# Folding the persistent values into the output matrix in a windowed attention kernel

### Which function is being tuned?

```python
h = rmsnorm(layernorm(x), gamma)
q, k, v = jnp.split(h @ w_qkv, 3, axis=-1)          # 16 heads of 64
q, k, v = (fold(q), fold(k), fold(v))               # windows of 128 tokens
k = jnp.concatenate([pmk, k], axis=3)               # pm_k: 16 heads x 16 x 64
v = jnp.concatenate([pmv, v], axis=3)               # pm_v: 16 heads x 16 x 64
sim = jnp.einsum('bwhid,bwhjd->bwhij', q, k) * scale
attn = jax.nn.softmax(jnp.where(mask, sim, -jnp.inf), axis=-1)
out = jnp.einsum('bwhij,bwhjd->bwhid', attn, v)
return out.transpose(0, 1, 3, 2, 4).reshape(B, Sp, 1024) @ w_out
```

### What was edited?

The persistent values are multiplied with their rows of `w_out` once, ahead of the first group: the block-diagonal values are transposed (`turn_pmv`), and `fold_pmv` forms `pmw`, which for each group of eight heads has 128 rows (head, persistent key) and 256 columns. `pmw` is split into a high and a low part. In the loop the addition of the persistent part into `pvb` is gone. GpSimd's packing multiplies with the reciprocal of the row sum in place of one, and the reciprocal is computed for this ahead of the normalisation (`inverse`). The transposed persistent probabilities enter the projection as two more terms of its sum (`project`). Their transposes stand later in TensorE's order and in `USES`, that of the last half behind the projection of the first window, and four of them are kept in place of two.

```diff
@@ -82,10 +82,10 @@
         with ExitStack() as place:
             raw = place.enter_context(nc.sbuf_tensor("raw", [P, LO * D], F32))
         with ExitStack() as place:
-            wout_h, wout_l, pmv_h, pmv_l, oT_l, pmT_l = (
+            wout_h, wout_l, pmw_h, pmw_l, oT_l, pmT_l = (
                 place.enter_context(nc.sbuf_tensor(name, shape, F32R)) for name, shape in (
-                    ("wout_h", [P, CH, D]), ("wout_l", [P, CH, D]), ("pmv_h", [P, 2, 8 * DH]),
-                    ("pmv_l", [P, 2, 8 * DH]), ("oT_l", [P, CH, P]), ("pmT_l", [P, 2, P])))
+                    ("wout_h", [P, CH, D]), ("wout_l", [P, CH, D]), ("pmw_h", [P, 2, D]),
+                    ("pmw_l", [P, 2, D]), ("oT_l", [P, CH, P]), ("pmT_l", [P, 4, P])))
         upw_h = shared("upw_h", [P, LO, D], F16)
         upw_l = shared("upw_l", [P, LO, D], F16)
         unscale = shared("unscale", [P, W * NI], F32)
...
@@ -266,9 +268,9 @@
 
             USES = ([(f"qk{m}", "A") for m in range(4)] + [("wo1", "D")]
                     + [(f"qk{m}", "A") for m in range(4, 8)] + [(f"v{m}", "A") for m in range(4)]
-                    + [("tab0", "D"), ("pm0", "D"), ("sc0", "A"), ("sc1", "A"), ("pm1", "D"), ("sc2", "A"),
-                       ("sc3", "A"), ("tab1", "D"), ("pm2", "D"), ("oT0", "D"), ("oT1", "D"), ("zT0", "D"), ("zT1", "D"),
-                       ("pm3", "D"), ("wo0", "D")])
+                    + [("tab0", "D"), ("sc0", "A"), ("pm0", "D"), ("sc1", "A"), ("sc2", "A"), ("pm1", "D"),
+                       ("sc3", "A"), ("tab1", "D"), ("oT0", "D"), ("oT1", "D"), ("zT0", "D"), ("zT1", "D"), ("pm2", "D"),
+                       ("wo0", "D"), ("pm3", "D")])
             NU = len(USES)
             UI = {name: n for n, (name, _) in enumerate(USES)}
             NA = sum(e == "A" for _, e in USES)
...
                             roots(i + 1)
                         pool.wait_ge(exp_done, NG * i + 2 * half + 2)
+                        pool.wait_ge(rcp, 4 * i + half + 1)
                         if half >= 2:
                             pool.wait_ge(aux_full, NU * i + UI[f"pm{half - 2}"] + 1)
 
                         pool.tensor_tensor(out=probpm[:, half % 2], in0=prob[half % 2][:, :, 0:PM],
-                                           in1=one[:].unsqueeze(2).broadcast_to([P, 8, PM]),
+                                           in1=recip[:].unsqueeze(2).broadcast_to([P, 8, PM]),
                                            op=ALU.mult).then_inc(pm_packed, 1)
 
-                pool.wait_ge(c_roots, 4)
+                pool.wait_ge(c_roots, 3)
                 roots(0)
                 body(0)
                 with pool.Fori(1, NI) as i:
...
@@ -463,6 +465,11 @@
                 def empty(i, name, outp, inp, scale=1.0):
                     act.wait_ge(aux_full, NU * i + UI[name] + 1)
                     act.activation(outp, inp, ACT.Copy, scale=scale).then_inc(aux_act, 1)
+
+                def pmv_turned(a):
+                    act.wait_ge(pw_ps, a + 1)
+                    act.activation(o[:, a * BANK:(a + 1) * BANK], ptb[:].rearrange("p c t -> p (c t)"),
+                                   ACT.Copy).then_inc(pw_ev, 1)
 
                 def oT_half(m):
                     return oT_h[:, 4 * (m % 2):4 * (m % 2) + 4, :]
...
@@ -501,8 +511,8 @@
                     if first:
                         act.wait_ge(w_split, 6)
                         act.wait_ge(sc_split, 4)
-                        act.wait_ge(d_pmv, 16 * 8)
-                        act.activation(pmv_h[:], pmv_bd[:], ACT.Copy).then_inc(split_hi, 1)
+                        act.wait_ge(pw_all, 1)
+                        act.activation(pmw_h[:], pvb[:].rearrange("p (a d) -> p a d", a=2), ACT.Copy).then_inc(split_hi, 1)
                         act.wait_ge(d_wout, 16)
                         act.activation(wout_h[:], wout[:], ACT.Copy).then_inc(split_hi, 1)
 
...
@@ -543,7 +553,7 @@
                             exps(n)
                         if n == 7:
                             z_high()
-                        if n % 2 == 0 and n > 0:
+                        if n == 3 or n == 5:
                             pm_high(n // 2 - 1)
                         if n == 0:
                             empty_v(2)
@@ -559,6 +569,7 @@
                         act.activation(probT[n % 2][:], ptb[:], ACT.Copy).then_inc(pt_ev, 1)
                         if n == 0:
                             empty_v(3)
+                    pm_high(2)
                     pm_high(3)
 
                 body(0, True)
...
@@ -818,6 +829,13 @@
                     dve.tensor_reduce(out=am[:, bass.ds(2 * i, 2)], in_=share[:], axis=AX.X, op=ALU.max,
                                       apply_absolute_value=True).then_inc(a_max, 1)
 
+                def empty_pm(i, half):
+                    dve.wait_ge(aux_full, NU * i + UI[f"pm{half}"] + 1)
+                    src = bank(f"pm{half}")[:, 0:P]
+                    dve.wait_ge(pm_hi, 4 * i + half + 1)
+                    dve.tensor_tensor(out=pmT_l[:, half], in0=src, in1=pmT_h[:, half].bitcast(F32),
+                                      op=ALU.subtract).then_inc(aux_dve, 1)
+
                 def body(i, first, own):
 
                     later = []
@@ -826,6 +844,8 @@
                             if n < 2:
                                 continue
                             piece()
+                            if n == 2:
+                                empty_pm(i - 1, 3)
                             if n == 2 or n == 3:
                                 oT_lo(ptb[:], 4 * i - 3 + n, n - 2, late_lo)
                             if n == WO1_AFTER:
@@ -838,19 +858,15 @@
                         dve.tensor_reduce(out=negmax[:, n], in_=sim[n % 2][:, :, 0:2 * KJ].rearrange(
                             "p e (j k) -> p e j k", k=KJ), axis=AX.X, op=ALU.max, negate=True).then_inc(max_done, 1)
 
-                    def empty_pm(half):
-                        dve.wait_ge(aux_full, NU * i + UI[f"pm{half}"] + 1)
-                        src = bank(f"pm{half}")[:, 0:P]
-                        dve.wait_ge(pm_hi, 4 * i + half + 1)
-                        dve.tensor_tensor(out=pmT_l[:, half % 2], in0=src, in1=pmT_h[:, half % 2].bitcast(F32),
-                                          op=ALU.subtract).then_inc(aux_dve, 1)
-
-                    def normalise(half):
+                    def inverse(half):
                         dve.wait_ge(exp_done, NG * i + 2 * half + 2)
                         if half > 0 or not first:
                             dve.wait_ge(norm_done, 4 * i + half)
+                            dve.wait_ge(pm_packed, 4 * i + half)
                         dve.reciprocal(recip[:], rowsum[:, 2 * half:2 * half + 2].rearrange("p a b -> p (a b)")
                                        ).then_inc(rcp, 1)
+
+                    def normalise(half):
                         dve.wait_ge(rcp, 4 * i + half + 1)
                         dve.wait_ge(pv_done, 4 * i + half + 1)
                         dve.tensor_tensor(
@@ -871,6 +887,8 @@
                             dve.wait_ge(ln_bn, W * i + 2 * W)
                         if n % 2 == 1 and n > 1:
                             normalise((n - 3) // 2)
+                        if n % 2 == 0 and n > 0:
+                            inverse(n // 2 - 1)
                         if n + 1 < NG:
                             maxima(n + 1)
                         if n == 1:
...
                                 split_z(w, bank(f"zT{w}"), W * i + W + w + 1, aux_dve)
-                        if n % 2 == 0 and n > 0:
-                            empty_pm(n // 2 - 1)
+                        if n == 3 or n == 5:
+                            empty_pm(i, n // 2 - 1)
                         for piece in share[n][:-1]:
                             piece()
                         if n == 6:
@@ -896,7 +914,8 @@
                             normed(i + 1)
                             rows_max(i)
                             empty_tab(i, 1, first)
-                    empty_pm(3)
+                    inverse(3)
+                    empty_pm(i, 2)
                     dve.wait_ge(tab_ready, W * i + W)
                     dve.memset(spare[:], 0.0)
                     own[0]()
...
@@ -931,10 +950,12 @@
                 wqkv_low(2, 1)
                 wsc_low(2)
                 wsc_low(3)
-                for n, (lo, rows, hi) in enumerate(((pmv_l, pmv_bd, pmv_h), (wout_l, wout, wout_h))):
-                    dve.wait_ge(split_hi, n + 1)
-                    dve.tensor_tensor(out=lo[:], in0=rows[:], in1=hi[:].bitcast(F32),
-                                      op=ALU.subtract).then_inc(split_lo, 1)
+                dve.wait_ge(split_hi, 1)
+                dve.tensor_tensor(out=pmw_l[:], in0=pvb[:].rearrange("p (a d) -> p a d", a=2), in1=pmw_h[:].bitcast(F32),
+                                  op=ALU.subtract).then_inc(split_lo, 1)
+                dve.wait_ge(split_hi, 2)
```

(74 more changed lines are left out.)

### What does the profiler show before the change?

One profiled execution on the slowest core, in us unless ns is written; L12 is line 12 of the kernel. 1 busy time (PEld: TensorE's weight loads), 2 busy tenths in 40 slices (PEclk: granted clock), 3 DMA queues, 4 the chain that ended last, 5 costly groups with the idle time before them and its releaser, 6 DMA issues. The chain is left out here.

```text
span 1777.7 us, 45921 instructions
## 1 busy us (share of the span) xinstructions
PE 1673.9 (94%) x16962; PEld 1411.5 (79%) x16962; DVE 1474.2 (83%) x4646; ACT 851.8 (48%) x2126; POOL 123.5 (7%) x240
## 2 busy tenths in 40 slices
PE   6999999999999999999954899999999999999999
PEld 5677787777777777778644788888988888889888
DVE  5588888888888888888885888888889888888896
ACT  2755556555555665555534333444444334444442
POOL 1000000000000000000038000000000000000000
PEclk9999999999999999999967899999999999999999
DMA  6011110001110011111400000000000000000000
GB/s 194 7 38 40 38 40 31 19 32 40 40 38 31 19 34 38 40 38 40 194 27 11 8 24 24 16 22 6 22 22 22 22 22 16 22 6 22 22 22 12
DMA packets 47253, 60.41 MB, mean 34 GB/s; under 512 B 5744, under 2 KB 38512, under 8 KB 46704
## 3 DMA queue, kind: packets, MB, share of 16 engines
q1 hardware_dynamic: 47216, 59.92, 10.3%
HBM read 43.98 MB, written 15.93 MB: 34 GB/s over the span
## 5 line engine op out<-in xcount | busy, mean ns | idle before, releaser
L1388 ACT ACTIVATE tok_h<-early 128x512 f16<-128x512 f32 x256 | 161.3, 630 | 307.4 <-DVE early L1512 306.9
L301 PE MATMUL ups<-upw_h,tok_l 128*128 128x256 f16 x1024 | 280.5, 274 | 21.0 <-DVE tok_l L1520 21.0
L302 PE MATMUL ups<-upw_l,tok_h 128*128 128x256 f16 x1024 | 280.3, 274 | 0.0
L303 PE MATMUL ups<-upw_h,tok_h 128*128 128x256 f16 x1024 | 280.2, 274 | 0.0
L303 PE MATMUL dps<-zb,wd_h 128*128 128x256 f16 x1024 | 279.1, 273 | 0.0
L302 PE MATMUL dps<-zb,wd_h 128*128 128x256 f16 x1024 | 279.1, 273 | 0.0
L301 PE MATMUL dps<-zb,wd_l 128*128 128x256 f16 x1024 | 279.1, 273 | 0.0
L1377 ACT ACTIVATE early<-dps,undo_d 128x512 f32<-128x512 f32 x256 | 175.8, 687 | 179.9 <-PE dps L303 178.5
L1512 DVE SCALAR_TENSOR_TENSOR early<-cps,g_s,early 128x512 f32<-128x512 f32 x256 | 189.9, 747 | 80.3 <-ACT early L1377 49.0
L523 ACT ACTIVATE prob<-sim,negmax 128x144 f32<-128x144 f32 x512 | 188.1, 392 | 26.0 <-DVE negmax L838 26.0
L1520 DVE TENSOR_TENSOR tok_l<-early,tok_h 128x512 f16<-128x512 f32 x256 | 175.1, 684 | 3.6
(11 more groups left out here) (216 smaller groups left out, 3745.9 us busy)
## 6 DMA issues: line engine op xcount, KB each, us to landing
xin<-in_L_attn_x SPq DMA_DIRECT2D x17, 256.0 KB, 3.6
z_scratch<-zhl SPq DMA_DIRECT2D x16, 256.0 KB, 2.0
share<-in_L_ffn_expert_down SPq DMA_DIRECT2D x16, 256.0 KB, 2.8
share<-in_L_ffn_expert_up SPq DMA_DIRECT2D x16, 256.0 KB, 3.0
xres<-in_L_attn_x SPq DMA_DIRECT2D x16, 256.0 KB, 2.7
out<-y SPq DMA_DIRECT2D x32, 128.0 KB, 1.7
early<-in_L_ffn_expert_down SPq DMA_DIRECT2D x1, 4096.0 KB, 12.7
rows<-in_L_ffn_expert_up SPq DMA_DIRECT2D x1, 4096.0 KB, 22.1
```

The lines of the kernel that those rows point to most:

```text
L301: pe.matmul(outp, wl, xh, start=first, stop=False)
L302: pe.matmul(outp, wh, xl, start=False, stop=False)
L303: return pe.matmul(outp, wh, xh, start=False, stop=last)
L1388: act.activation(tok_piece(tok_h, n), tok_piece(g, n), ACT.Copy).then_inc(tok_hi, 1)
```

### What were the times without the change?

| | |
|---|---|
| median of 3 runs | 1778.33 us (1777.8 to 1780.54) |
| the profiled execution's own time | 1779.38 us |
| its span | 1777.7 us |
| TensorE busy | 1673.9 us (94%) |
| VectorE busy | 1474.2 us (83%) |
| ScalarE busy | 851.8 us (48%) |
| GpSimd busy | 123.5 us (7%) |
| granted TensorE clock, mean | 0.981 |

### What did the forecast say?

TensorE was taken to bound the attention stage. From 1778.3 us, minus 29 (columns) and 8 (wait), plus 14 (given back) and 6 (once and the rest), came 1761, lowered to 1759 us; range 1749 to 1768.

### Did it help?

| | before | after |
|---|---|---|
| median | 1778.13 us (4 runs, 1777.8 to 1780.54) | 1757.34 us (4 runs, 1756.95 to 1760.1) |
| span of the profiled execution | 1777.7 us | 1755.2 us |
| TensorE busy | 1673.9 us (94%) | 1651.2 us (94%) |
| VectorE busy | 1474.2 us | 1464.8 us |
| ScalarE busy | 851.8 us | 853.2 us |

A forecast was written before the change was run, and what follows sets the result against it.

The forecast's parts named there:

- the vanished wait: Attention loop: output transposes no longer wait for a persistent-probability bank's emptying; 0.5 us per iteration, 8 us in all.
- the give-back: Attention loop: longer exponentials wait (0.5 to 0.8 us) and next iteration's first matmul (0.2); together 0.9 us per iteration, 14 in all.
- The columns that leave: Attention loop: three 512-column matmuls into the value bank removed four times per iteration, freeing 3.2 us of TensorE's queue.
- The columns that come: Output projection: six 256-column matmuls added twice per iteration, costing 1.4 us per iteration.
- Who limits the last group: Last two groups: ScalarE gets no faster, TensorE already waits for exponentials; expected loss 0.5 to 0.8 us per iteration.
- The first matmul of the next iteration: Iteration start: it now waits for the output bank VectorE has just begun to empty, some 0.2 us.
- Done once: One-time work: eight transposes and eight f32 matmuls (0.34 us each), 5 us with hand-overs; longer last projection adds 0.7 us.
- The feared chain: Reciprocal, GpSimd's scaling, later transpose: TensorE waits 0.6 us at four places per iteration, 38 us, ending at 1785; slower 0.03.

### Why was the prediction right, and where its terms were off?

1757.34 us were measured where 1759 was forecast, in a range of 1749 to 1768. The main cause is the one named: TensorE's queue sets the attention loop, and the change takes more out of it than it puts in. It took three matmuls of 512 columns (a trio) out of each of the four halves of an iteration, and put six matmuls of 256 columns into each of its two projections. With only the trios left out of the old kernel, it fell from 1778.4 to 1745.6 us, 32.8 us; with only the new 256-column matmuls left out of the changed kernel, it fell from 1757.3 to 1737.5 us, so that they cost 19.8 us. The difference is 13 us. The other 7 to 8 us come from the new order of the bank uses and transposes: a kernel with the old matmuls in the new order took 1771.4 us, 7.0 us under the old one, the setup of the folded matrix included. Within the loop the two parts are closer: of the 1.38 us by which an iteration became shorter (52.98 to 51.60 us), the new order by itself gives 0.61 and the columns 0.77.

The forecast for an iteration, 1.8 us from the columns and 0.5 from a wait less 0.9 given back, is 1.4 us. That it fell on the measured 1.38 is in part luck: the vanished wait was worth 0.2 us more and the give-back was 0.2 us larger, 3 us each way in 16 iterations. Lowering the forecast from the sum of 1761 to 1759 us had the wrong reason as well: the give-back was no smaller than assumed; the work done once was.

- **The columns that leave.** The forecast took 3.2 us of queue per iteration, and the trace has 3.18. Only three of the four trios are gained, since the one of the third half stood between a chain of ScalarE's work and the transposes that wait for its end. This was foreseen as a give-back of 0.5 to 0.8 us per iteration and was 0.82: the wait for the exponentials ahead of the last group rose from 0.15 to 0.67 us. Another 0.13 us that nothing in the forecast stood for went to slightly longer matmuls around the removed ones.
- **The columns that come.** 1.4 us per iteration were forecast, 1.41 is in the timeline, and the period fell by 1.36 us without them. None of it was hidden. The Trainium skill, on its page "TensorE: Matmul & The Clock Gate", Back-to-back issue gap, gives N / 2.4 + 2.5 ns between isolated matmuls, 109 ns at 256 columns and 216 at 512. For a stream of weight loads and matmuls, the Trainium skill gives about 131 ns at 512 columns in the same section. The matmuls here are such a stream, each with a weight load of its own, and yet the f16 ones stand by the first figure (410.71 to 410.82 us in the old kernel, and 0.215 us apart at 512); the measurement decides. The split f32 ones stand 0.12 and 0.23 us apart, a little over it.
- **The order.** The transposes of the output lost their wait for a persistent-probability bank: 0.5 us per iteration forecast, 0.70 measured (1.62 us became 0.92). That is the 0.47 us shown as idle and the hand-over around it.
- **Who limits the last group.** ScalarE. With two of its four exponentials there left out, the wait vanished, and the kernel took 1747.8 us, 9.5 us less.
- **The first matmul of the next iteration.** It waits for the output bank, as forecast: its weight load is released by VectorE's emptying of that bank (eight waits of 0.2 us between 400 and 800 us in the changed kernel), and the matmul starts 0.14 us later instead of the forecast 0.2:

```profile
PEld aux L303 <- DVE y L825: 1.7, 8, 0.2
```

- **Done once.** This term was too dear: 5 us forecast, with 0.7 more for the last projection. Inside it the matmuls were priced too cheaply: eight plain f32 matmuls of 256 columns (16 records) started at 50.69 us and the next instruction at 54.14, so 0.43 us each and not 0.34:

```profile
50.69 3.62 PE L1078 MATMUL pvb<-wout,o 128*128 128x256 f32 x16
54.14 0.41 PE L1151 MATMUL sim<-maskneg,identb 128*128 128x288 bf16 x2
```

  The stage still ended its first iteration 0.9 us early. That iteration's own gain up to its store is about 2.4 us by the segments of a later one (3.2 and 0.7 gained, 0.7 and 0.8 lost), which leaves 1.5 us for all that is done once. About 1.4 us of that came as a gift: in the first projections matmuls of 256 columns started 0.21 us apart until 40.35 us in the old trace, and until 37.56 us in the new one, and 0.11 us apart from then on. So the setup itself costs some 3 us by this estimate. That is less than its matmuls and transposes hold the queue, since part of it falls into time in which TensorE waited for ScalarE: that wait was 3.43 us and is 2.48.
- **The feared chain** from the reciprocal over GpSimd's scaling to the transpose never shows: TensorE has no wait for a packed probability in the kernel after. The reciprocal of the third half starts at 442.27 us, GpSimd is done by 443.04, and the transpose runs at 447.45. The 1785 us named for this case also left out the 14 us that the forecast itself gives back elsewhere; with them, if none of it overlaps, it is 1799.

The Trainium skill says on "FP8 and Floating Point Precision", TensorE Precision Notes, that true FP32 takes four passes through the array. Four times the 0.109 us of an f16 matmul with 256 columns would be 0.44 us, and the measured 0.43 us agrees. The forecast had scaled the matmuls of the scores instead, which have 64 rows: they hold the queue 0.17 us for 144 columns, 1.2 ns per column, where the full-height ones of the fold took 1.7 ns.

One error of reading was made after the forecast. For the kernel with the old matmuls in the new order 1786 us were expected, and 1771.4 came, because the 0.8 us wait in the changed kernel's trace was booked to the new order. It belongs to the matmuls taken out ahead of it. The length of the stretch from the first transpose of the output to the last transposes of probabilities shows it: 3.77 us with or without a trio in the new order, 4.40 and 4.41 us in the old.

### What carries over to other kernels?

When work is folded into another product, price both sides in the queue of the engine that is full, by the distance from start to start, and then look at each removed piece for a wait right behind it: a piece that stands in front of a wait is free already, and removing it only makes the wait longer. Measure a stretch between two fixed points in several variants. What stays equal is set by another engine's chain, here two copies, one more copy and four exponentials on ScalarE, and only work taken from that chain, or an earlier start of it, shortens the stretch.

### What was not expected of the hardware?

- The moment at which the first matmuls of 256 columns pass from 0.21 to 0.11 us apart moves between executions: 40.35 us in the kernel before and 37.56 us in the kernel after, whose matmuls up to there are the same, and between these two in the four other kernels. The difference is 1.4 us of the time, and the granted clock in the rows of that stretch says 1.00 in both. Windows of the kernel before and of the kernel after (us, TensorE, weight loads, VectorE, ScalarE, GpSimd, granted clock, DMA share, GB/s):

```profile
38.00:39.00 1.00, 1.00 (x6) 0.75 (x5) 0.00 (x0) 0.30 (x1) 0.00 (x0) 1.00 0.00 0
```

```profile
38.00:39.00 1.00, 1.00 (x12) 0.89 (x10) 0.00 (x0) 0.28 (x1) 0.00 (x0) 1.00 0.00 0
```

Six matmuls in a microsecond against twelve, with the same clock beside them. No run here shows why the clock row reads full there. Where the clock row and the distances differ, the distances are what the time is made of.

- A wait of 3.43 us in the first iteration of the kernel before, and one of 2.48 us in the changed kernel, are each followed by some microseconds at a granted clock of 0.50, 1.2 GHz (61 to 64 us in the first, 62 to 65 us in the second). That stretch can be twice as long for the same program. The changed kernel without the new 256-column matmuls differs from the changed kernel only from its first projection on, and after the same wait of 2.48 us its clock reads 0.50 from 64 to 70 us. With its first matmuls at the slow distance until 39.68 us, it brought its first store at 94.6 us, where 91.9 would be expected from the changed kernel's 92.6 and six matmuls less. So the one-time stretch of a single profiled execution is uncertain by up to about three microseconds, which is more than the 0.9 us by which the changed kernel's first store is earlier.
